# Moving small operations of six transformer layers between VectorE, ScalarE and GpSimd

**Profiler page.** One profiled execution on the slowest core, in us unless ns is written; L12 is line 12 of the kernel. 1 busy time (PEld: TensorE's weight loads), 2 busy tenths in 40 slices (PEclk: granted clock), 3 DMA queues, 4 the chain that ended last, 5 costly groups with the idle time before them and its releaser, 6 DMA issues. The chain is left out here.

```text
span 710.7 us, 15996 instructions; the slowest of 8 cores (698.0 to 710.7 us)
## 1 busy us (share of the span) xinstructions
PE 627.1 (88%) x5727; PEld 354.0 (50%) x5727; DVE 536.4 (75%) x1118; ACT 448.0 (63%) x894; POOL 388.4 (55%) x359
## 2 busy tenths in 40 slices
PE   3727999999998987689997899999999999999985
PEld 2402233333332323256665556766666666666664
DVE  5646477787774766798886888889888888998862
ACT  4601366676664664356766767777777777777761
POOL 5500000222020032687885989789788887977840
PEclk9955599999996999999999999999999999999996
DMA  6633122324442220365233452454352464433210
GB/s 132 163 103 104 50 84 84 107 84 136 138 158 85 76 94 20 75 197 126 62 76 128 122 121 60 132 172 117 92 184 62 105 178 109 119 92 85 67 31 11
DMA packets 56614, 73.56 MB, mean 104 GB/s; under 512 B 11604, under 2 KB 37208, under 8 KB 55756
## 3 DMA queue, kind: packets, MB, share of 16 engines
q1 hardware_dynamic: 55184, 71.67, 36.7%
q10 hardware_dynamic: 840, 0.84, 0.4%
q0 software_dynamic: 512, 0.02, 0.0%
HBM read 54.80 MB, written 17.56 MB: 102 GB/s over the span
## 5 line engine op out<-in xcount | busy, mean ns | idle before, releaser
L1806 ACT ACTIVATE probs<-exp_ps 128x448 f32<-128x448 f32 x256 | 128.3, 545 | 106.1 <-PE exp_ps L1742 60.6
L1818 DVE TENSOR_REDUCE maxima<-max_ps 128x1 f32<-128x1024 f32 x112 | 134.7, 1216 | 69.1 <-PE max_ps L1710 41.0
L989 POOL TENSOR_TENSOR rn<-ss,minus_half 128x8 f32<-128x8 f32 x78 | 130.0, 1676 | 23.9 <-DVE ss L790 21.4
L996 POOL TENSOR_TENSOR t<-t 128x512 f32<-128x512 f32 x78 | 99.4, 1275 | 42.5 <-DVE t L817 41.8
L1905 POOL DMA_DIRECT2D qst<-mrow x16 | 8.6, 538 | 192.3 <-DVE mrow L1839 192.3
L1740 PE MATMUL exp_ps<-qst,kst 85*128 85x448 bf16 x256 | 83.4, 382 | 4.5 <-DMA qst<-mrow 3.6
L441 PE MATMUL proj_ps<-wqkv,xs 128*128 128x512 f32 x156 | 81.6, 606 | 2.9 <-DVE t L817 2.1
L1755 PE MATMUL acc_ps<-probs,vst 128*9 128x448 f32 x512 | 65.3, 584 | 3.8 <-ACT probs L1806 3.5
L815 DVE TENSOR_TENSOR t<-proj_ps,rot 128x512 f32<-128x512 f32 x78 | 53.5, 686 | 19.1 <-ACT sq L660 19.0
L1702 PE MATMUL max_ps<-kmx,qmx 32*128 32x512 bf16 (+1 forms) x256 | 49.1, 435 | 16.3 <-DMA band<-lines 12.2
L696 ACT ACTIVATE kT<-turn_ps 64x512 f32<-64x512 f32 x80 | 47.4, 592 | 12.5 <-PE turn_ps L458 9.6
(11 more groups left out here) (210 smaller groups left out, 1230.4 us busy)
## 6 DMA issues: line engine op xcount, KB each, us to landing
vw<-v_rows SPq DMA_DIRECT2D x38, 512.0 KB, 6.5
v_rows<-vals SPq DMA_DIRECT2D x40, 256.0 KB, 2.0
wqkv<-in_L_ffn_Wqkv SPq DMA_DIRECT2D x6, 1536.0 KB, 8.4
band<-lines SPq DMA_DIRECT2D x16, 288.0 KB
kst<-k_rows SPq DMA_DIRECT2D x16, 288.0 KB
ctx_rows<-y SPq DMA_DIRECT2D x14, 224.0 KB
wo_l<-in_L_ffn_Wo SPq DMA_DIRECT2D x6, 512.0 KB, 10.0
k_rows<-parts_k SPq DMA_DIRECT2D x8, 256.0 KB
```

Of the source, the lines that this page charges most:

```text
L989: pool.tensor_tensor(rn[:, c, :], ss[:, c, :], minus_half[:, 0:HC], ALU.pow)\
L996: pool.tensor_tensor(t1[:, c, :], t1[:, c, :], t2[:, c, :], ALU.add).then_inc(C["rot_summed"][c], 1)
L1806: act.activation(probs[step % PROBS][:, :], exp_ps[:, step % RING, 0:FRAME], ACT.Exp)\
L1818: dve.tensor_reduce(maxima[:, h % 2, qt, half:half + 1], max_ps[j % 2][:, :, :], AX.XY, ALU.max)\
```

**Timings so far.**

- time, median of 3 runs: 708.73 us (708.49 to 710.05)
- the profiled execution: its time: 712.5 us
- its span on the slowest core: 710.7 us
- busy: TensorE (PE), VectorE (DVE), ScalarE (ACT), GpSimd (POOL): 627.1, 536.4, 448.0, 388.4 us
- layers, 318 to 710.7 us: the same: 360.58, 322.80, 278.51, 306.96 us

**Task.**

```python
def attn_layer(x, Wqkv, qs, ksc, Wo):          # x is shift_tokens(x)
    q, k, v = (sh(t) for t in jnp.split(x @ Wqkv, 3, -1))   # 16 heads of 64
    q, k = l2norm(q) * qs, l2norm(k) * ksc
    q = q * cos * scale + rotate_half(q) * sin * scale
    k = k * cos / scale + rotate_half(k) * sin / scale
    out = local_attention(q, k, v)              # windows of 32, each looks at 64 keys, scores * 8
    return out.transpose(0, 2, 1, 3).reshape(b, n, INNER) @ Wo

def ffn_layer(x, g, bln, W1, b1, W2, b2):
    xn = (x - mu) / jnp.sqrt(var + 1e-05) * g + bln
    a, gate = jnp.split(xn @ W1 + b1, 2, -1)
    return a * jax.nn.gelu(gate, approximate=False) @ W2 + b2

for i in range(6):
    x = attn_layer(shift_tokens(x), ...) + x
    x = ffn_layer(shift_tokens(x), ...) + x
```

**Patch.**

1. The clamp of the sums of squares (`max` with 1e-24) moves from VectorE to GpSimd, ahead of the power. The factor 1/64 of the queries' sums goes out of the clamp, and 8 into the rotation tables instead, on the host.
2. The rotation multiplies the swapped halves in one operation of 512 columns, through an access pattern that reads them swapped, and no longer in two of 256.
3. The scale and shift of the feedforward norm moves from VectorE to ScalarE, between the second copy of the values and the exponential of the second half.
4. The two copies of the turned attention outputs out of PSUM move from ScalarE to VectorE: one ahead of the reduction of the squares of chunk 0, one behind it, both ahead of `carry_k` and the feedforward addition.

```diff
--- before.py
+++ after.py
@@ -711,13 +711,6 @@
                 act.activation(pT[:, PC * j:PC * j + PC, :], turned(("probs", j, n)), ACT.Copy)\
                    .then_inc(H["probs_copied"][j], 1)
 
-            def copy_out(n, j):
-                if n not in att:
-                    return
-                after(act, S["wo_ready"], att[n] - 1)
-                act.activation(oT[:, PC * j:PC * j + PC, :], turned(("out", j, n)), ACT.Copy)\
-                   .then_inc(H["out_copied"][j], 1)
-
             def fill_xf(n):
                 m = att.get(n)
                 if m is None:
@@ -741,6 +734,16 @@
                 after(act, S["var_ready"], att[n] - 1)
                 act.activation(dev2[:, :], dev[:, :], ACT.Square).then_inc(S["dev_squared"], 1)
 
+            def scale_and_shift(n):
+                m = att.get(n)
+                if m is None:
+                    return
+                layer = units[n][0]
+                act.wait_ge(ffn_weights[layer % 2], loaded(layer, FFN_DMAS))
+                after(act, S["xhat_ready"], m)
+                act.activation(xn[:, :], xn[:, :], ACT.Identity, scale=lnc[layer % 2][:, 0:1],
+                               bias=lnc[layer % 2][:, 1:2]).then_inc(S["xn_ready"], 1)
+
             def gelu(n):
                 if n not in att:
                     return
@@ -757,8 +760,6 @@
                 copy_probs(n - 1, 1)
                 gelu(n - 2)
                 copy_q(n, 0)
-                copy_out(n - 1, 0)
-                copy_out(n - 1, 1)
                 square(n, 1)
                 copy_k(n, 2)
                 fill_xs(n + 1)
@@ -773,6 +774,7 @@
                 square(n + 1, 3)
                 copy_probs(n, 0)
                 copy_v(n + 1, 1)
+                scale_and_shift(n - 1)
                 exp(n, 1)
 
         @block.vector
@@ -785,10 +787,6 @@
                 after(dve, C["rn_ready"][c], i - 1)
                 dve.tensor_reduce(ss[:, c, :], sq[:, c, :].rearrange("p (h d) -> p h d", d=DH), AX.X, ALU.add)\
                    .then_inc(C["ss_ready"][c], 1)
-                after(dve, C["ss_ready"][c], i)
-
-                dve.tensor_scalar(ss[:, c, :], ss[:, c, :], 1e-24, QK_SCALE ** -2 if c < QC else 1.0,
-                                  ALU.max, ALU.mult).then_inc(C["ss_clamped"][c], 1)
 
             def rotate(n, c):
 
@@ -804,7 +802,8 @@
                     after(dve, k_normed[c - QC], i - 1)
                 elif i:
                     after(dve, S["turn_ready"], turn_of["q", c, attending[i - 1]])
-                v = proj_ps[projection_of[kind, c, n] % 2][:, :].rearrange("p (h d) -> p h d", d=DH)
+                bank = proj_ps[projection_of[kind, c, n] % 2][:, :]
+                v = bank.rearrange("p (h d) -> p h d", d=DH)
                 o1 = t1[:, c, :].rearrange("p (h d) -> p h d", d=DH)
                 o2 = t2[:, c, :].rearrange("p (h d) -> p h d", d=DH)
                 first = 0 if c < QC else 2
@@ -813,9 +812,10 @@
                 def table(i, a, b):
                     return rot[layer % 2][:, i, t:t + 1, a:b].to_broadcast([P, HC, b - a])
                 dve.tensor_tensor(o1, v, table(first, 0, DH), ALU.mult)
-                dve.tensor_tensor(o2[:, :, 0:half], v[:, :, half:DH], table(first + 1, 0, half), ALU.mult)
-                dve.tensor_tensor(o2[:, :, half:DH], v[:, :, 0:half], table(first + 1, half, DH), ALU.mult)\
-                   .then_inc(C["rot_ready"][c], 1)
+                swapped = bass.AP(bank.tensor, bank.offset + half, [bank.ap[0], [DH, HC], [-half, 2], [1, half]])
+                by_half = rot[layer % 2][:, first + 1, t:t + 1, :].rearrange("p o (s d) -> p o s d", s=2)
+                dve.tensor_tensor(o2.rearrange("p h (s d) -> p h s d", s=2), swapped,
+                                  by_half.to_broadcast([P, HC, 2, half]), ALU.mult).then_inc(C["rot_ready"][c], 1)
 
             def carry_k(n):
 
@@ -869,6 +869,15 @@
                 dve.tensor_tensor(ob[:, r, :], out_ps[j][:, :, :], rden[:, r].unsqueeze(2).to_broadcast([P, HC, DH]),
                                   ALU.mult).then_inc(H["o_scaled"][j], 1)
 
+            def copy_out(n, j):
+                if n not in att:
+                    return
+                i = turn_of["out", j, n]
+                after(dve, S["turn_ready"], i)
+                after(dve, S["wo_ready"], att[n] - 1)
+                dve.tensor_copy(oT[:, PC * j:PC * j + PC, :], turn_ps[i % 2][:, :].rearrange("p (a b) -> p a b", b=P))\
+                   .then_inc(H["out_copied"][j], 1)
+
             def add_attn(n):
                 if n not in att:
                     return
@@ -896,15 +905,10 @@
                 m = att.get(n)
                 if m is None:
                     return
-                layer = units[n][0]
-                dve.wait_ge(ffn_weights[layer % 2], loaded(layer, FFN_DMAS))
                 after(dve, S["rstd_spread"], m)
                 after(dve, S["gates_up"], m - 1)
                 after(dve, S["values_up"], m - 1)
                 dve.tensor_tensor(xn[:, :], dev[:, :], rstd_ps, ALU.mult).then_inc(S["xhat_ready"], 1)
-                after(dve, S["xhat_ready"], m)
-                dve.tensor_scalar(xn[:, :], xn[:, :], lnc[layer % 2][:, 0:1], lnc[layer % 2][:, 1:2], ALU.mult, ALU.add)\
-                   .then_inc(S["xn_ready"], 1)
 
             def hidden(n):
                 if n not in att:
@@ -941,7 +945,9 @@
                 denominators(n - 1, 1)
                 scale_out(n - 1, 1)
                 hidden(n - 2)
+                copy_out(n - 1, 0)
                 add_squares(n, 0)
+                copy_out(n - 1, 1)
                 carry_k(n)
                 add_rest(n)
                 add_ffn(n - 2)
@@ -983,6 +989,8 @@
                 if not (n in att if c < QC else 0 <= n < N):
                     return
                 i = count(n, c)
+                after(pool, C["ss_ready"][c], i)
+                pool.tensor_scalar(ss[:, c, :], ss[:, c, :], 1e-24, None, ALU.max).then_inc(C["ss_clamped"][c], 1)
                 after(pool, C["ss_clamped"][c], i)
                 if c < QC:
                     after(pool, H["scores_scaled"][c], i - 1)
@@ -2098,7 +2106,8 @@
     power = (t - f32(SEQ // 2)) / f32(WINDOW // 2)
     scale = np.power(base_scale[None, :], power[:, None])
     cos, sin, inv = np.cos(freqs), np.sin(freqs), f32(1.0) / scale
-    rows = [np.concatenate([cos * scale, cos * scale], 1), np.concatenate([-sin * scale, sin * scale], 1),
+    by_query = scale * f32(QK_SCALE)
+    rows = [np.concatenate([cos * by_query, cos * by_query], 1), np.concatenate([-sin * by_query, sin * by_query], 1),
             np.concatenate([cos * inv, cos * inv], 1), np.concatenate([-sin * inv, sin * inv], 1)]
     tables = np.stack(rows).astype(f32).reshape(4, FRAME_TILES, P, DH)
     return np.ascontiguousarray(tables.transpose(2, 0, 1, 3))
```

**Effect.** The edit hardly moved the run time (+0.39%).

The kernel after takes 711.58 us (median of 20 runs) beside 709.27 us for the kernel before in the same rounds: ratio 1.0039, 95% interval 1.0022 to 1.0057. It is slower by 2 to 3 us, a small difference but clear of the noise; 717 us was forecast. In some executions the cores of one die run at a lower granted clock and take longer; the ratios, and the times given for the experiments, are of the others.

What follows compares the result with a forecast made beforehand. TensorE, busy 277.35 of 295.00 us in a fixed cycle, was taken as the bound, so only its waits count. About 0.4 x 19 = 8 us lost, with 1 us allowed for GpSimd, gave 717 us, range 702 to 727.

Steps and rivals of the forecast that it cites:

- The mechanism of the copies: VectorE ahead of the feedforward addition: two copies, 1.37 us together, end it 0.2 to 0.5 us later, delaying TensorE's next turn.
- the relief of VectorE ahead of the hidden product: VectorE before the hidden product: usable only up to the matmuls of the values, moving the product up 0.7 us.
- the scale and shift on ScalarE: ScalarE, ahead of an exponential: the moved operation adds perhaps 0.1 us.
- the clamp in this stretch: VectorE up to the feedforward addition: the clamp taken away there saves 0.2 to 0.5 us.
- the same loss in all 19 units: Whole run: about 0.4 us lost in every unit, 0.4 x 19 = 8 us.
- 1 us allowed for GpSimd: GpSimd in the five units where it also scales tables: its added clamps do not fit, 1 us in all.
- The mean of 0.5 us per clamp: VectorE: each of four clamps moved away relieves it of about 0.5 us per unit.
- GpSimd is short of time only where it scales tables: GpSimd: four more clamps fit in the cycle except in five units that scale tables; 1 us in all.
- the 0.4 of the forecast: GpSimd: each of the four added clamps was taken to cost 0.4 us.
- The rival of the forecast: Whole unit: VectorE and GpSimd waits matter more, copies are cheaper than a rotation; cycle 0.3 us shorter, 703 us; faster 0.24.
- The cycle of 19.3 us: Whole kernel: the order of work is one fixed cycle of about 19.3 us per unit.

**Why the direction was right and the size was not.**

In what follows the layers' time is that of core 0 from the first of the 19 units to the last, 373.3 us before and 375.9 after. In five units GpSimd also scales the rotation tables of the next layer (21.2 us before); the others are ordinary (19.9 us before).

**The main cause.** The change is a sum of large effects of both signs that nearly cancel. Two placements in it each lengthen a wait of TensorE in the ordinary unit. With the two copies of the turned attention outputs put back on ScalarE the layers took 6.4 us less than after the change, and the kernel was faster than the original, ratio 0.992 (0.990 to 0.995). With the scale and shift left on ScalarE but moved behind the exponential, they took 6.6 us less, ratio 0.994 (0.991 to 0.998). With both, 12.4 us less, ratio 0.984 (0.978 to 0.989, from two runs beside three). That kernel's layers take 9.8 us less than the original's, and this is what the rest of the change gives: clamps on GpSimd, merged rotation, scale and shift off VectorE. Less 9.8 and plus 12.4 leaves 2.6 us, measured as a ratio of 1.0039. The clamps have a large part in the gain: with these put back alone the layers took 12.5 us more, though most of that came through the exponential that the scale and shift now delays. With the scale and shift put back on VectorE altogether the layers took 3.1 us less than after the change, ratio 0.9999 to the original.

**The mechanism of the copies was right, its number was luck.** The forecast said that the copies stand ahead of the feedforward addition, that this addition releases TensorE's turn of the next tile, and that the relief of VectorE ahead of the hidden product could be used only up to the matmuls of the values, so that the addition would end 0.2 to 0.5 us later. The copies alone, without the rest, confirm the path: the addition came 1.1 us later, and so did the next tile. After the change the addition ended 0.34 us later in an ordinary unit (12.74 to 13.08 us after the mask matmul that opens the second half of the scores), inside the forecast. But the scale and shift on ScalarE, which the forecast had booked apart, made up 0.45 us of delay there, more than the whole. With the scale and shift moved behind the exponential, and the copies where the change puts them, the addition came 0.1 us earlier than in the original: the hidden product came forward by 1.02 us (10.74 to 9.72 us after the same matmul) and not 0.7, since the matmuls of the values came earlier too (by 0.16 us), the copies cost 1.20 us from start to start and not 1.37, and the clamp in this stretch gave 0.30. So the copies in the change's order, with its relief, cost less than forecast, and the term beside them more.

**The scale and shift was sized at a fifth.** It was put at "perhaps 0.1 us". It takes 494 ns on ScalarE and stands ahead of an exponential that TensorE already waited for (its weight load for 0.24 us, now 0.74). The exponential started 0.50 us later, TensorE's turn of its probabilities with it, and the matmuls of the values 0.46 us later than with the scale and shift behind the exponential. Moved there it let the ordinary unit go from 20.2 to 19.7 us, and the total by some 6 us. The delayed exponential and the copies lie in one row, ahead of the same addition, so their delays add: the trace after shows both gaps, 0.48 us at the probabilities and 0.53 us at the next tile, and closing one did not close the other.

**The step that failed: the same loss in all 19 units, and more in those with tables.** The forecast's sum was 0.4 x 19 = 8 us, with 1 us allowed for GpSimd in the five units in which it scales tables. Together that is 8.6 us; measured were 2.6. The ordinary unit grew by 0.25 us: the eight later ones grew by 2.0 us and not 3.2. The four with tables in the later layers did not grow but shrank by 0.3 to 0.4 us each, 1.4 us in all, where the sum has them grow by 2.4: these 3.8 us are the largest part of the miss. The reason lay in the kernel before and was not looked for. Its timeline in such a unit:

```profile
606.41 1.04 POOL L1015 TENSOR_TENSOR sm<-sm,mx 128x512 f32<-128x512 f32 x1
...
606.52 0.96 DVE L790 TENSOR_SCALAR ss<-ss 128x8 f32<-128x8 f32 x1
...
607.41 3.09 POOL L204 TENSOR_TENSOR rot<-rot_base,qks 128x256 f32<-128x256 f32 x6
...
608.11 0.49 DVE L790 TENSOR_SCALAR ss<-ss 128x8 f32<-128x8 f32 x1
...
608.83 0.93 DVE L906 TENSOR_SCALAR xn<-xn,lnc 128x128 f32<-128x128 f32 x1
...
609.90 0.88 PE L573 MATMUL small_a<-xn,w 128*114 128x128 f32 x6 [0.78 <-DVE xn L906]
```

The clamp starts 0.11 us behind an operation of GpSimd and ends 0.03 us behind its end, although the same clamp takes 0.17 us at its shortest. The scale and shift falls into the middle of the table products, takes 0.93 us where it takes 0.35 otherwise, and TensorE waits 0.78 us for it. The mean of 0.5 us per clamp, on which the forecast rested, hid this: it is a mixture of 0.17 us and of longer ones, which end just behind an operation of GpSimd. The Trainium skill (SBUF — State Buffer, section "SBUF: two separate sides") describes a port pair that VectorE and GpSimd share, an exclusive lock that some forms of VectorE operation and GpSimd's operations hold for a whole instruction; the trace agrees, with a clamp of 0.96 us that ends where GpSimd's 1.04 us end. It does not agree for GpSimd's power: an ordinary unit of the kernel before has

```profile
567.42 3.24 POOL L989 TENSOR_TENSOR rn<-ss,minus_half 128x8 f32<-128x8 f32 x2
...
567.96 0.17 DVE L790 TENSOR_SCALAR ss<-ss 128x8 f32<-128x8 f32 x1
```

a clamp of 0.17 us in the middle of a power, so not every operation of GpSimd holds VectorE up. The change takes clamps and scale and shift off VectorE, and this wait of TensorE, 3.1 us in four times, is gone. It stays gone when either the clamps or the scale and shift alone are put back on VectorE. GpSimd pays for it in the same units: its keys are normed later, and TensorE waits for them,

```profile
613.86 0.66 PE L458 MATMUL turn_ps<-ident,kn 128*128 128x128 f32 x4 [0.47 <-POOL kn L1013]
```

0.47 us in the unit shown, a wait that the kernel before did not have there. That part of the forecast, that GpSimd is short of time only where it scales tables, was right in place; it was smaller than what left. (A clamp takes GpSimd 0.24 us, not the 0.4 of the forecast.)

**The rival of the forecast** was a cycle shorter by 0.3 us, 703 us. It did not come in this order of work. With either the copies or the scale and shift placed elsewhere the ordinary unit was 0.2 us shorter than in the original, and with both 0.6 us. (The cycle of 19.3 us that the forecast starts from is too short: an ordinary unit took 19.9, one with tables 21.2.)

**What stays open.** The merged rotation was not run by itself, so its share of the relief is not known, nor is that of the clamps with the two placements mended. The first three units grew by 1.8 us together, more than three ordinary ones; with both repairs they took 0.9 us less than before. For the second of them, which grew by 0.7 us, the trace after shows a further delay: the copy of carried keys on VectorE, directly ahead of the addition, takes 1.43 us beside a sum of GpSimd, where it takes 0.42 in an ordinary unit, and TensorE waits 1.15 us for the addition.

```profile
355.20 1.43 DVE L829 COPY kT<-kT 128x512 f32<-128x512 f32 x1
```

Why the third grew as well was not traced through. Nor was a kernel tried in which the copies stay on VectorE but behind the addition: TensorE's output projection waits for both of them.

**What to carry to other kernels.**

When work is moved between engines that run a fixed order, price each moved operation at its new place by what stands directly behind it in that engine's order: half a microsecond of ScalarE ahead of an exponential that TensorE waits for cost some 6 us, though ScalarE was idle for 30% of that stretch. Ask for each kind of unit apart, and for the shortest as well as the mean duration of a small operation: a mean of 499 ns over a minimum of 171 held waits written down as work. A change that comes out near zero may hold a large gain: each part that was undone or moved by itself showed 3 to 12 us here. And a term that comes out as forecast is not yet a term understood: the delay of the addition did so because two errors offset each other.

**What the runs showed of the hardware.**

- Some VectorE operations are held up by some GpSimd operations, and the profile books the wait as their duration. The clamp of 128 x 8 ranges from 171 to 1116 ns, the scale and shift of 128 x 128 from 345 to 940 ns, both with operands in SBUF alone; the copy of 128 x 512 inside SBUF goes from 0.42 to 1.43 us in the kernel after. Long ones end 0.03 to 0.3 us behind a sum or product of GpSimd. Its power (1.64 us) held up none that started in its middle: clamps beside it took 0.17 us, the scale and shift 0.35. The full-width rotations, which read PSUM, range from 675 to 693 ns, and the reduction of the squares, which reads SBUF, from 672 to 686, in all units.
- So moving small operations from VectorE to GpSimd can help twice: VectorE is rid of the operation and of the wait in it. The Trainium skill (Perfetto Trace Analysis, section "Optimizing Scalar/DVE Operations") warns that moving work between these two "might not help", as they share a port. Here it did: four clamps at 238 ns each on GpSimd instead of 499 on VectorE were worth 12.5 us with everything else as the change has it, in a kernel in which GpSimd had room but for the units with tables.
- Reading swapped halves through one access pattern with a step backwards costs VectorE nothing: 681 ns for 512 columns beside 686 for the same product in order, and beside twice 415 for the two halves.
